# Causal attention in pairs of heads: first scores on two 64-row tiles, single output bank, and the mask of the second scores added by VectorE

## What was changed

First scores of both heads of a pair are made for one query tile together. Head 0 has its stack in rows 0 to 63 and head 1 in rows 64 to 127, with the last part of each stack cut to fit, and each head owns two banks (0, 1 and 2, 3). The rows of the maxima are put at 72 and at 8. The second scores now run through query half 0 first (four key tiles), then half 1 (eight), and one bank holds the output of either half, which ScalarE copies out and SyncE stores as soon as it is copied. The product with an identity that adds the causal mask on the diagonal tiles is gone from TensorE; VectorE adds the mask in PSUM, before the exponential, for both heads at once where their banks are neighbours. VectorE has these additions between its row maxima.

```diff
+PAIR_PLACES = (((0, 0, 3, 0), (1, 0, 3, 24), (2, 0, 3, 48)),
+               ((0, 0, 3, 64), (1, 0, 3, 88), (2, 0, 2, 112), (2, 2, 3, 0)))
+PAIR_SHIFT = (72, 8)
...
-    SMALL, LARGE, S2, OB = 0, 1, 3, 6
+    S1, S2, OB = (0, 2), 4, 7
+    HALF = 64
     RING2 = 3
-    units = [(kt, c) for kt in range(KTS) for c in range(CH) if kt * P < (c + 1) * GROUP]
+    units = [(kt, c) for c in range(CH) for kt in range(KTS) if kt * P < (c + 1) * GROUP]
...
-    turns = list(range(10)) + ["sums"] + list(range(10, 15)) + ["max"] + list(range(15, 2 * NU))
-    order = [3, 5, 1, 7, 2, 6, 0, 4]
+    turns = list(range(14)) + ["sums", "max"] + list(range(14, 2 * NU))
+    order = [3, 7, 0, 4, 6, 5, 2, 1]
...
+    masks_before = {0: (0,), 1: (1, 2), 2: (3,), 5: (8, 9), 6: (10,), 7: (11,)}
...
-            def first_scores(i, m):
-                qt, bank = max_banks(m)
-                maxed.wait(pe, i.times(NQ, m - 2))
-                q, k = qs[i.slot(4)], ks[i.slot(4)]
-                h = m // KTS
-                for c in range(CH):
+            def first_scores(i, g):
+                qt = order[g]
+                maxed.wait(pe, i.times(NQ, 2 * g - 1))
+                last = qt * P // GROUP
+                for c in range(last + 1):
                     n = min(GROUP, (qt + 1) * P - c * GROUP)
-                    if n > 0:
-                        op = nc.tensor.matmul(ps[:, bank + c, 0:n], q[0:STACK, h, qt * P:(qt + 1) * P],
-                                              k[0:STACK, h, c * GROUP:c * GROUP + n], start=True, stop=True)
-                op.then_inc(s1_mm.sem, 1)
+                    for h in (0, 1):
+                        rows = slice(h * HALF, (h + 1) * HALF)
+                        op = nc.tensor.matmul(ps[:, S1[h] + c, 0:n], qs[i.slot(4)][rows, h, qt * P:(qt + 1) * P],
+                                              ks[i.slot(4)][rows, h, c * GROUP:c * GROUP + n], start=True, stop=True)
+                        if c == last:
+                            op.then_inc(s1_mm.sem, 1)
...
-                if diagonal:
-                    op = nc.tensor.matmul(ps[:, bank(t, j.c), o:o + P], S.ident_b[:], S.mask_kq[:],
-                                          start=False, stop=True)
...
+                second(0, 3)
                 first(0)
...
+                second(3, 6)
+                first(1)
+                if two:
+                    weigh(j, 0)
+                second(6, 10)
                 first(2)
+                if two:
+                    weigh(j, 1)
+                second(10, 14)
                 first(3)
+                if three:
+                    sum_up(i - 3)
+                if there(n, 1):
+                    turn_shift(i - 1)
+                second(14, 17)
                 first(4)
                 if two:
+                    weigh(j, 2)
+                second(17, 20)
                 first(5)
                 if two:
                     weigh(j, 3)
+                second(20, 22)
+                first(6)
                 if two:
                     weigh(j, 4)
                 second(22, 24)
+                first(7)
...
-                        s2_mm.wait(act, j.times(2 * NU, t))
+                        if u in diagonals:
+                            masked.wait(act, j.times(MASKS, diagonals.index(u)))
+                        else:
+                            s2_mm.wait(act, j.times(2 * NU, t))
...
+            def mask(j, u):
+                s2_mm.wait(dve, j.times(2 * NU, 2 * u + 1))
+                low, high = sorted((bank(2 * u, j.c), bank(2 * u + 1, j.c)))
+                if high == low + 1:
+                    triangles = ps[:, low:high + 1, offset(u):offset(u) + P]
+                    op = nc.vector.tensor_tensor(triangles, triangles, bcast_heads(S.mask_kq[:]), ALU.add)
+                else:
+                    for b in (low, high):
+                        triangle = ps[:, b, offset(u):offset(u) + P]
+                        op = nc.vector.tensor_tensor(triangle, triangle, S.mask_kq[:], ALU.add)
+                op.then_inc(masked.sem, 1)
 
             def step(i, n):
                 for m in range(NQ):
+                    if m % 2 == 0 and m // 2 in masks_before and there(n, 2):
...
+                        for u in masks_before[m // 2]:
+                            mask(i - 2, u)
```

More of the change, by code:

```diff
@@ L537, in bcast, with bcast_heads @@
     return v.rearrange("p (a o) -> p a o", o=1).broadcast_to([P, v.shape[-1], n])
+def bcast_heads(v):
+    return v.rearrange("p (o n) -> p o n", o=1).broadcast_to([P, 2, v.shape[1]])
 def by_tile(v):
@@ L1439, in load_stack_pair @@
     for n in (0, 1):
-        for r in range(PARTS):
-            rows = slice(r * PARTS * HD, (r + 1) * PARTS * HD)
+        for r, first, end, at in PAIR_PLACES[n]:
+            rows = slice(at, at + (end - first) * HD)
             q = S.q_parts[bass.ds(b, 1), r, bass.ds(h + n, 1), :, :].rearrange("b h d t -> (b h) d t")
-            sp.dma_start(q_stack[rows, n, :], q.broadcast_to([PARTS, HD, SEQ])).then_inc(loaded, 16)
-            k = S.k_parts[bass.ds(b, 1), :, bass.ds(h + n, 1), :, :].rearrange("b a h d t -> (b a) (h d) t")
+            sp.dma_start(q_stack[rows, n, :], q.broadcast_to([end - first, HD, SEQ])).then_inc(loaded, 16)
+            k = S.k_parts[bass.ds(b, 1), first:end, bass.ds(h + n, 1), :, :].rearrange("b a h d t -> (b a) (h d) t")
             sp.dma_start(k_stack[rows, n, :], k).then_inc(loaded, 16)
@@ L1454, in attend_pairs @@
     VD = LATENT
-    SMALL, LARGE, S2, OB = 0, 1, 3, 6
+    S1, S2, OB = (0, 2), 4, 7
+    HALF = 64
     RING2 = 3
-    units = [(kt, c) for kt in range(KTS) for c in range(CH) if kt * P < (c + 1) * GROUP]
+    units = [(kt, c) for c in range(CH) for kt in range(KTS) if kt * P < (c + 1) * GROUP]
     NU = len(units)
-    FIRST = CH
-    ADDS = NU - FIRST
+    added_units = [u for u, (kt, c) in enumerate(units) if kt > 0]
+    ADDS = len(added_units)
     COUPLES = NU // 2
     RING = 5
-    turns = list(range(10)) + ["sums"] + list(range(10, 15)) + ["max"] + list(range(15, 2 * NU))
-    order = [3, 5, 1, 7, 2, 6, 0, 4]
+    turns = list(range(14)) + ["sums", "max"] + list(range(14, 2 * NU))
+    order = [3, 7, 0, 4, 6, 5, 2, 1]
     NQ = 2 * KTS
-    LOADS = 16 * (4 * PARTS + 1)
+    LOADS = 16 * (2 * sum(len(p) for p in PAIR_PLACES) + 1)
     NP = HEADS // 2
@@ L1483, in attend_pairs @@
     sums_out = sb("sums_out", [P, GROUP])
-    (s1_mm, maxed, split, m_mm, m_read, s2_mm, exped, pv_mm, added, last_added, also_added, sum_mm, sum_read, o_read0, o_read1) = [
-        steps(n) for n in ("s1_mm maxed split m_mm m_read s2_mm exped pv_mm added last_added also_added sum_mm sum_read o_read0 "
+    (s1_mm, maxed, split, m_mm, m_read, s2_mm, masked, exped, pv_mm, added, last_added, also_added, sum_mm, sum_read, o_read0, o_read1) = [
+        steps(n) for n in ("s1_mm maxed split m_mm m_read s2_mm masked exped pv_mm added last_added also_added sum_mm sum_read o_read0 "
                            "o_read1").split()]
@@ L1497, in weights @@
     def weights(j, u, h):
[L1499 to L1502, removed]
+        o, (kt, c) = offset(u), units[u]
+        if kt == 0:
+            return acc[:, j.slot(2), h, c, o:GROUP]
+        return prob[:, added_units.index(u) % RING, h, o:GROUP]
     BOTH = slice(0, 2)
+    diagonals = [u for u, (kt, c) in enumerate(units) if kt * P >= c * GROUP]
+    MASKS = len(diagonals)
+    masks_before = {0: (0,), 1: (1, 2), 2: (3,), 5: (8, 9), 6: (10,), 7: (11,)}
+    adds_before = {5: (1, 2, 3), 6: (5, 6)}
     def bank(what, c):
@@ L1525, in add @@
         if kt == 1:
-            pv_mm.wait(eng, j.times(2 * NU, 2 * c + last))
+            pv_mm.wait(eng, j.times(2 * NU, 2 * units.index((0, c)) + last))
         else:
-            wait_for_added(eng, j, units.index((kt - 1, c)) - FIRST, last)
+            wait_for_added(eng, j, added_units.index(units.index((kt - 1, c))), last)
         sums = acc[:, j.slot(2), heads, c, offset(u):GROUP]
@@ L1605, in second_scores @@
                 o = offset(u)
-                diagonal = kt * P >= c * GROUP
                 wait_for_bank(pe, t, j.c)
-                op = nc.tensor.matmul(ps[:, bank(t, j.c), o:GROUP], ks[j.slot(4)][:, h, kt * P:(kt + 1) * P],
-                                      qs[j.slot(4)][:, h, c * GROUP + o:(c + 1) * GROUP], start=True,
-                                      stop=not diagonal)
-                if diagonal:
-                    op = nc.tensor.matmul(ps[:, bank(t, j.c), o:o + P], S.ident_b[:], S.mask_kq[:],
-                                          start=False, stop=True)
-                op.then_inc(s2_mm.sem, 1)
+                nc.tensor.matmul(ps[:, bank(t, j.c), o:GROUP], ks[j.slot(4)][:, h, kt * P:(kt + 1) * P],
+                                 qs[j.slot(4)][:, h, c * GROUP + o:(c + 1) * GROUP], start=True,
+                                 stop=True).then_inc(s2_mm.sem, 1)
             def weigh(j, couple):
@@ L1620, in weigh @@
```

(103 more changed lines are left out.)

3 lines of the change are left out of this document (removed).

## The computation

```python
q = (x @ Wq + bq).reshape(Bv, Tv, N_HEAD, HEAD_DIM)       # Bv = 4, Tv = 1024
k = (x @ Wk + bk).reshape(Bv, Tv, N_HEAD, LATENT)         # LATENT = 64
v = (x @ Wv + bv).reshape(Bv, Tv, N_HEAD, LATENT)
qc = jnp.einsum('bthd,dl->bthl', q, Wc)
att = jnp.einsum('bthl,bshl->bhts', qc, k) * SCALE
causal = jnp.tril(jnp.ones((Tv, Tv), dtype=bool))
att = jnp.where(causal[None, None], att, -jnp.inf)
att = jax.nn.softmax(att, axis=-1)
y = jnp.einsum('bhts,bshl->bthl', att, v).reshape(Bv, Tv, N_HEAD * LATENT)
return y @ Wo + bo
```

## Baseline

| | before |
|---|---|
| median of three runs | 3004.97 us (2996.91 to 3008.22) |
| profiled execution: own time, span | 3005.19 us, 3003.2 us |
| mean granted TensorE clock | 0.946 |
| TensorE matmul busy | 2472.0 us (82%) |
| VectorE busy | 2302.1 us (77%) |
| ScalarE busy | 1892.6 us (63%) |
| GpSimd busy | 1221.6 us (41%) |
| line 1779 (row maxima), VectorE | 382.6 us |
| line 1738 (exponentials with four forms), ScalarE | 270.5 us |
| lines 1598, 1608 (first, second scores), TensorE | 215.2 us, 204.3 us |

### One profiled run, no edit

How to read it: one execution, slowest core, us unless ns; L and a number is a source line. 1 busy time by engine, 2 the same in 40 slices (tenths; PEclk the granted TensorE clock), 3 DMA queues, 4 the chain that set the end, 5 groups by cost and what they waited for, 6 DMA issues and landing times. The chain is left out here.

```text
span 3003.2 us, 43398 instructions
## 1 busy us (share of the span) xinstructions
PE 2472.0 (82%) x13082; PEld 1088.4 (36%) x13254; DVE 2302.1 (77%) x4200; ACT 1892.6 (63%) x3760; POOL 1221.6 (41%) x1394
## 2 busy tenths in 40 slices
PE   6897799999999799969999999996846565655666
PEld 4544222222222354424444444375721111111266
DVE  7777788888888567866666666676459999999963
ACT  2212588888888511216666666604639999999864
POOL 2014534433334201528898888911731121200036
PEclk8999899999999989979999999996979999999879
DMA  4002322222233200552222222254221111111133
GB/s 101 1 1 74 99 75 75 75 75 75 75 101 90 85 1 1 178 190 72 88 88 88 89 89 86 84 210 139 79 77 43 44 41 43 42 43 33 28 80 91
DMA packets 193925, 229.11 MB, mean 76 GB/s; under 512 B 55824, under 2 KB 122128, under 8 KB 193248
## 3 DMA queue, kind: packets, MB, share of 16 engines
q1 hardware_dynamic: 158960, 193.15, 20.2%
q0 software_dynamic: 31360, 30.05, 4.1%
q10 hardware_dynamic: 3376, 3.15, 0.4%
HBM read 139.72 MB, written 87.95 MB: 76 GB/s over the span
## 5 line engine op out<-in xcount | busy, mean ns | idle before, releaser
L1350 DVE TENSOR_REDUCE neg_max<-ps 128x1 f32<-128x1024 f32 x512 | 601.9, 1219 | 99.3 <-PE ps L1243 91.6
L1323 ACT ACTIVATE prob<-ps 128x512 f32<-128x512 f32 x1024 | 556.1, 601 | 95.1 <-PE ps L1257 81.8
L2650 DVE TENSOR_REDUCE neg_max<-ps 128x1 f32<-128x1024 f32 x512 | 581.1, 1208 | 13.6 <-PE ps L2444 13.6
L2520 ACT ACTIVATE ps<-ps,neg_max 128x1024 f32<-128x1024 f32 x512 | 557.3, 1089 | 23.1 <-DVE neg_max L2650 22.2
L1530 POOL TENSOR_TENSOR acc<-acc,prob 128x512 f32<-128x512 f32 (+3 forms) x320 | 535.0, 1691 | 65.2 <-PE ps L1624 31.7
L1779 DVE CUSTOM_DVE_ANT_0 ps<-ps,mask_strip 128x512 f32<-128x512 f32 (+7 forms) x512 | 382.6, 777 | 221.7 <-PE ps L1598 221.7
L2444 PE MATMUL ps<-k_stack,q_stack 128*128 128x512 bf16 x1000 | 317.1, 402 | 252.0 <-ACT ps L2520 232.3
L1738 ACT ACTIVATE prob<-ps 128x512 f32<-128x512 f32 (+3 forms) x640 | 270.5, 473 | 210.2 <-PE ps L1612 149.7
L1257 PE MATMUL ps<-q_stack,k_stack 128*128 128x512 bf16 x946 | 293.4, 387 | 12.5 <-DMA k_low<-k_parts 5.6
L1267 PE MATMUL ps<-prob,v 128*32 128x512 f32 x2048 | 281.4, 621 | 3.7 <-ACT prob L1323 0.7
L2444 PEld LDWEIGHTS ps<-k_stack,q_stack 128*128 128x128 bf16 x1024 | 62.2, 98 | 502.1 <-ACT ps L2520 424.0
(11 more groups left out here) (368 smaller groups left out, 3923.2 us busy)
## 6 DMA issues: line engine op xcount, KB each, us to landing
q_stack<-q_parts SPq DMA_DIRECT2D x576, 48.0 KB
k_stack<-k_parts SPq DMA_DIRECT2D x576, 48.0 KB
o_quads<-o_out SPq DMA_DIRECT2D x64, 256.0 KB
v<-v_wide SPq DMA_DIRECT2D x32, 512.0 KB
o_pairs<-o_out SPq DMA_DIRECT2D x64, 256.0 KB
num<-o_pairs SPq DMA_DIRECT2D x8, 2048.0 KB, 8.3
q_parts<-parts SPq DMA_DIRECT2D x24, 384.0 KB, 2.8
k_parts<-parts SPq DMA_DIRECT2D x24, 384.0 KB, 2.7
```

Source lines behind the costliest of these rows:

```text
L1323: nc.scalar.activation(prob[:, m % RING, :], ps[:, bank(m), :], ACT.Exp).then_inc(exped.sem, 1)
L1350: nc.vector.tensor_reduce(neg_max[:, i.slot(2), m:m + 1], ps[:, first:first + 2, :].rearrange("p b n -> p (b n)"), AX.X, ALU.max, negate=T ...
L2520: nc.scalar.activation(s, s, ACT.Exp, bias=neg_max[:, n % 2, qt:qt + 1], accum_out=sums[:, cols(n * KTS + qt, 1)]).then_inc(summed.sem, 1)
L2650: nc.vector.tensor_reduce(neg_max[:, n % 2, qt:qt + 1], ps[:, first:first + 2, :], AX.XY, ALU.max, negate=True).then_inc(maxed.sem, 1)
```

## A guess before measuring

It took TensorE to bound the stage; its work falls to 16.5 us a step, but VectorE's 16 us plus 5 to 6 us idle make about 21, 1.6 more, 50 us over 32 steps: 3050 us, range 2960 to 3105.

## Timing with the edit

The kernel now needs 4.0% more time.

The changed kernel takes 3121.73 us (median; 3115.35 to 3124.28) against 3001.96 us before in the same runs: 119.8 us slower, ratio 1.0398, 95% interval 1.0385 to 1.0412.

A forecast was written before the change was run, and what follows sets the result against it.

The forecast's parts named there:

- TensorE bounds the stage before: In the stage that changes, before the change: TensorE sets the pace, busy 99.45 of 100 us at clock 1.00.
- VectorE's work rises to 16 us a step: On VectorE: eight mask additions of about 0.42 us, 3.4 us a step, join 12.6 us of maxima.
- VectorE stands idle for 5 to 6 us a step: Followed through one step: VectorE waits some 5 to 6 us, so a step comes to about 21 us.
- the ring of three banks: PSUM banks for second scores, freed by exponentials of 0.55 us each, which on eight of twelve units wait for a mask.
- around units 1 and 2: One place in the followed step where VectorE was forecast idle, 1.3 us.
- ahead of the fourth query tile: VectorE forecast idle 2 us where four full exponentials and an output copy stand before the fourth tile.
- around units 8 and 9: One place in the followed step where VectorE was forecast idle, 1 us.
- two 64-row tiles save half of the first scores, 2.0 us a step: On TensorE: 9,216 columns of first scores a step at 0.42 ns, run two tiles at once, save 2.0 us.
- what TensorE saves is a gain, up to GpSimd's 17.5 us: Strongest opposing case: waits overlap better, the step falls near GpSimd's 17.5 us, about 2945 us in all; chance of faster 0.26.
- the clock may fall with the stalls: TensorE's granted clock may drop when it stalls; it was 0.76 where TensorE was busy 72 of 100 us.
- the joint wait of both heads: TensorE may start a tile's first scores only after both maxima of the tile before, and VectorE waits for them.
- the hand-over: Second scores to VectorE's mask to exponential: exponentials on eight of twelve units wait for a mask that queues behind maxima.

## Looking back

### Why the prediction was wrong: the right direction, too little idle time on VectorE

The main cause of the 120 us (3001.96 to 3121.73): the second scores' mask went to VectorE, where it stands between second scores and exponential. With that alone undone the kernel took 3029.7 us, 92 us less. With no mask at all it took 3022.0, so the mask costs 8 us on TensorE and 100 on VectorE. The other 28 us are what the rest of the arrangement costs: with the mask on TensorE a step takes 20.0 us where it took 19.4, which is 20 us in 32 steps, and the end of the stage is 6 us longer. Which part of the arrangement costs them was not separated.

- That TensorE bounds the stage before: its 99.45% busy time speaks for it. No run took work from TensorE with all else as before, so it is not shown by more than that.
- That VectorE's work rises to 16 us a step: right. 68.89% of 22.8 us is 15.7. A double addition took 440 ns, forecast 420.
- That VectorE stands idle for 5 to 6 us a step behind the ring of three banks, the masks and the first scores: this is the step that failed, in size. It stood idle for 7.1 us. A unit is one key tile of the second scores against one half of the queries, twelve a step. The forecast named three places, 4.3 us in all: around units 1 and 2 (forecast 1.3, measured 0.90), ahead of the fourth query tile (2, measured 2.18), around units 8 and 9 (1, measured 1.06). These came to 4.1 us. It named no others, and the other waits came to 3.0 us: 0.95 us ahead of the third tile, where the ring waits for the mask of unit 3 behind the two longest maxima, 1.13 us ahead of the fifth, where the banks of sums and maxima come free one after the other, and 0.26 and 0.67 us ahead of the masks of units 10 and 11. So the step was 22.8 us and not 21, 109 us in all and not 50. The profile before already held a warning: VectorE was busy for 65.09% of a 19.4 us step, so it stood idle for 6.8 us. The forecast let that fall to 5 or 6 while the change added waits, and did not set the two figures against each other. With 6.8 us kept, its own 16 us of work would have made 22.8.
- Not in the sum at all: the end of the stage. From the last maximum to the output stage it is 12 us longer. The inversion of the sums (a reciprocal of 3.34 us and its casts) now stands among VectorE's masks of the last pairs; before, no mask was behind it. Of the 72 us between the forecast (3050) and the measured time, about 58 are the steps (1.8 us in each of 32) and 12 this end. How much of the 12 the inversion makes was not tried. With the mask on TensorE the stretch is 48.1 us, against 54.0 with it on VectorE and 42.0 before, so about half of the 12 us goes with the masks. The reciprocal and the masks around it, in the changed kernel:

```profile
2030.98 0.43 DVE L1776 TENSOR_TENSOR ps<-ps,mask_kq 128x256 f32<-128x256 f32 x1 [2.10 <-PE ps L1619]
2031.33 3.34 DVE L2111 RECIPROCAL sums<-sums 96x512 f32<-96x512 f32 x1
...
2039.44 0.43 DVE L1776 TENSOR_TENSOR ps<-ps,mask_kq 128x256 f32<-128x256 f32 x1 [1.55 <-DMA num<-r_sums]
```

- That two 64-row tiles save half of the first scores, 2.0 us a step: too much. At one tile both heads took 0.49 us instead of 0.78, where half would be 0.39. TensorE's busy time with the mask left on it fell by 0.7 us a step (18.6 against 19.3), where 2.0 had been forecast.
- That what TensorE saves is a gain, up to GpSimd's 17.5 us: wrong, even without the mask. With the mask on TensorE, TensorE stood idle for 1.4 us a step, 0.8 of it waiting for ScalarE to free one of three banks, behind four full exponentials and the copies of output and sums, and the step was 20.0 us. With no mask anywhere GpSimd was at 88.75% and the step at 19.7 us.
- That the clock may fall with the stalls: it did not in the steps. It stayed at 1.00 from 1500 to 2000 us, with TensorE 79% busy.

What rivals came to: waiting for each head's maximum alone took 3121.0 us, against 3121.7, so the joint wait of both heads is not the cause while the masks are on VectorE; without them it was not tried. Shortening VectorE's additions from 118.0 to 53.6 us with all waits kept took 3091.2 us, 30.5 us less, so about a third of the 92 us went with about half of the work, 0.47 us for each us of it. Carried on to no work at all, that gives an estimate of 56 us for the additions' time and 44 for the hand-over, out of the 100 us between the changed kernel and the one with no mask. The Trainium skill, TensorEngine Tiling (Array Packing), section "Restrictions and Gotchas", says that row tiles write to different PSUM banks and so raise the pressure on PSUM. That is how it stands here: side by side the first scores take four banks, and the outputs are left with one, for which the order of units was changed. That this order makes the waits of 0.8 us a step for ScalarE is argued from the timeline, not shown by a run; the older order or a fourth bank for the ring was not tried.

### What to carry to other kernels

Work moved to an engine with spare time is not free if it comes to stand between a producer and its consumer on a short ring: it pays for the queue in front of it (at one tile the mask began 0.7 us after TensorE had begun its scores, behind a maximum of 1.26 us), for its own time, and for the bank that it holds meanwhile. Price it by a run that leaves the work out altogether: in this arrangement 8 us was all that taking the mask from TensorE could give back. And when a step is followed, follow every wait to the end of the round, sum what stands there, and hold the sum against the idle time that the profile before already shows.

### What the runs showed of the hardware

- An addition of 128x256 float32 took 440 ns in place in PSUM and 1063 ns on average with both inputs and the output in SBUF, with GpSimd busy for 71% of the time. Two in a row took 4.02 us while GpSimd added there, and one took 0.42 us while GpSimd stood idle.
- A VectorE addition of 8 columns took 174 ns and one of 16 columns 191 ns, against 297 for 128, so more than half of a short addition's time did not shrink with its columns.
- Products of two heads on rows 0 to 63 and 64 to 127 ran side by side whether they were issued alternately or head by head: 0.48 and 0.49 us for the same four, where one head alone took 0.39.
